# One running sum per group on GpSimd, weighted sums two by two, and a max unit behind each pair of scores

### What is the reference?

```python
# x: (1, 2048, 512)
x = x + _layernorm(attn(_layernorm(x)))
x = x + _layernorm(ffn(_layernorm(x)))
# attn: q, k, v from x @ w_attn.T; rotary q, k
scores = jnp.einsum('bhqd,bkd->bhqk', q, k) * HEAD_DIM ** (-0.5)
attn = jax.nn.softmax(scores, axis=-1)
out = jnp.einsum('bhqk,bkd->bhqd', attn, v)   # then @ w_out.T
# ffn: x @ (weight * scale_weight[:, None]).T + bias
```

### What was edited?

Before, each group has four sums of four chunks and four totals. After, GpSimd adds ten of a group's sixteen chunks, one behind the other, into one running sum; six chunks are first added onto others by accumulating DMAs inside `probs` (`PAIRS`), and TensorE does one total per group, in step 6 of the next group. The last group keeps four sums and four totals. The weighted sums, one in nearly every step before, between the two pairs of scores, stand two by two at the end of every even step. Of the two max units of a step the first now stands behind the first pair of scores and the second behind the second pair; before, both stood behind the second pair. The steps in which the result of the group before is taken, inverted, scaled and split move with the total.

```diff
@@ -51,26 +51,31 @@
+PAIRS = [(1, 3), (4, 5), (6, 7), (9, 10), (11, 12), (13, 14)]
+ADDED = [0, 2, 1, 4, 8, 6, 9, 11, 15, 13]
+ADDS = len(ADDED) - 1
+SECOND = {b: i for i, (a, b) in enumerate(PAIRS)}
+assert sorted(ADDED + list(SECOND)) == list(range(KC))
 SET = 4
-SUMS = KC // SET
-PV_OLD = {0: [14], 1: [15]}
-PV_NEW = {3: [0, 1], **{c: [c - 2] for c in range(4, KC)}}
-TOTAL_OLD = {2: [2], 3: [3]}
-TOTAL_NEW = {9: [0], 12: [1]}
+SETS = KC // SET
+TOTAL_STEP = 6
+LAST_TOTALS = {14: [0, 1]}
 PACE = [2] * KC
 FIRST_PACE = [3, 3, 3, 3, 3, 3, 3, 3, 3, 3, 2]
 MAX_END = 10
 TURN_STEP = 12
-TAKE_STEP = 2
-INVERT_STEPS = [3, 4, 5, 6]
-SCALE_STEP = 7
-SPLIT_STEP = 8
+TAKE_STEP = 1
+INVERT_STEPS = [7, 8, 9, 10]
+SCALE_STEP = 11
+SPLIT_STEP = 12
 PIECES = len(INVERT_STEPS)
 PIECE = QB // PIECES
-LATE_SLOTS = 2
+LATE_SLOTS = 1
 assert sum(PACE) == UNITS and sum(FIRST_PACE) == UNITS and len(FIRST_PACE) == MAX_END + 1
...
@@ -457,30 +462,54 @@
             pool.wait_ge(wout_split, 2)
             pool.wait_ge(q_turned, TILES)
-            def sum_pair(g, i):
-                pool.wait_ge(pv_done, g * KC + SET * i + 1)
-                pool.wait_ge(exp_done, HG * (g * KC + SET * i + 2))
-                nc.gpsimd.dma_start(probs[:, ring(g, SET * i), :], probs[:, ring(g, SET * i + 1), :],
+            def add_pair(g, i):
+                a, b = PAIRS[i]
+                pool.wait_ge(pv_done, g * KC + a + 1)
+                pool.wait_ge(exp_done, HG * (g * KC + b + 1))
+                nc.gpsimd.dma_start(probs[:, ring(g, a), :], probs[:, ring(g, b), :],
                                     accum_op=ALU.add).then_inc(pair_summed[i], 16)
-            def sum_set(g, i):
-                at = chunk_sum[:, i % 2, :]
-                pool.wait_ge(exp_done, HG * (g * KC + SET * i + 4))
-                wait(pool, den_done, g * SUMS + i - 1)
-                nc.gpsimd.tensor_tensor(at, probs[:, ring(g, SET * i + 2), :], probs[:, ring(g, SET * i + 3), :],
-                                        ALU.add).then_inc(half_summed, 1)
-                pool.wait_ge(half_summed, g * SUMS + i + 1)
-                pool.wait_ge(pair_summed[i], 16 * (g + 1))
-                nc.gpsimd.tensor_tensor(at, at, probs[:, ring(g, SET * i), :], ALU.add).then_inc(set_summed, 1)
+            def wait_chunk(g, c):
+                pool.wait_ge(exp_done, HG * (g * KC + c + 1))
+                for i, (a, b) in enumerate(PAIRS):
+                    if c == a:
+                        pool.wait_ge(pair_summed[i], 16 * (g + 1))
+            def sum_first(g):
+                wait(pool, den_done, g - 1)
+                wait_chunk(g, ADDED[0])
+                wait_chunk(g, ADDED[1])
+                nc.gpsimd.tensor_tensor(chunk_sum[:, g % 2, :], probs[:, ring(g, ADDED[0]), :],
+                                        probs[:, ring(g, ADDED[1]), :], ALU.add).then_inc(added, 1)
+            def sum_next(g, k):
+                wait_chunk(g, ADDED[k])
+                pool.wait_ge(added, g * ADDS + k - 1)
+                nc.gpsimd.tensor_tensor(chunk_sum[:, g % 2, :], chunk_sum[:, g % 2, :],
+                                        probs[:, ring(g, ADDED[k]), :], ALU.add).then_inc(added, 1)
             for g in range(NG - 1):
-                for i in range(SUMS):
-                    sum_pair(g, i)
-                    sum_set(g, i)
-            for i in range(0, SUMS, 2):
-                sum_last(pool, nc.gpsimd, i, half_summed, (NG - 1) * SUMS + i, set_summed)
+                add_pair(g, 0)
+                sum_first(g)
+                add_pair(g, 1)
+                sum_next(g, 2)
+                add_pair(g, 2)
+                sum_next(g, 3)
+                sum_next(g, 4)
+                add_pair(g, 3)
+                sum_next(g, 5)
+                add_pair(g, 4)
+                sum_next(g, 6)
+                add_pair(g, 5)
+                sum_next(g, 7)
+                sum_next(g, 8)
+                sum_next(g, 9)
+            for i in range(0, SETS, 2):
+                sum_last(pool, nc.gpsimd, i, set_part_summed, set_summed)
             def slots(j):
                 for u in range(4):
@@ -577,12 +606,12 @@
                 wait(act, pv_done, n - PRING + 1)
                 if n >= PRING:
                     g, c = divmod(n - PRING, KC)
-                    if g == NG - 1 or c % SET == 0:
-                        wait_set(act, g, c // SET)
-                    elif c % SET == 1:
-                        act.wait_ge(pair_summed[c // SET], 16 * (g + 1))
+                    if g == NG - 1:
+                        wait_set(act, c // SET)
+                    elif c in SECOND:
+                        act.wait_ge(pair_summed[SECOND[c]], 16 * (g + 1))
                     else:
-                        act.wait_ge(half_summed, g * SUMS + c // SET + 1)
+                        act.wait_ge(added, g * ADDS + max(ADDED.index(c), 1))
             for g in range(NG):
                 for c in range(KC):
@@ -740,7 +769,7 @@
             def invert(g, i):
                 part = den_ps[:, i * PIECE:(i + 1) * PIECE]
-                dve.wait_ge(den_done, (g + 1) * SUMS)
+                dve.wait_ge(den_done, g + 1 if g < NG - 1 else g + SETS)
                 nc.vector.reciprocal(part, part).then_inc(den_inv, 1)
             def scale_att(g):
...
@@ -929,15 +958,24 @@
                                             start=(c == 0), stop=(c == KC - 1))
                 last.then_inc(pv_done, 1)
-            def total(g, i):
-                if i == 0:
-                    wait(pe, att_ready, 2 * g)
-                wait_set(pe, g, i)
+            def total(g):
+                wait(pe, att_ready, 2 * g)
+                pe.wait_ge(added, (g + 1) * ADDS)
                 for h in range(HG):
                     last = nc.tensor.matmul(den_ps[h * D:(h + 1) * D, :], ones[:],
-                                            chunk_sum[:, i % 2, h * QB:(h + 1) * QB],
-                                            start=(i == 0), stop=(i == SUMS - 1))
+                                            chunk_sum[:, g % 2, h * QB:(h + 1) * QB], start=True, stop=True)
+                last.then_inc(den_done, 1)
+            def total_last(i):
+                if i == 0:
+                    pe.wait_ge(att_ready, 2 * (NG - 1))
+                wait_set(pe, i)
+                for h in range(HG):
+                    last = nc.tensor.matmul(den_ps[h * D:(h + 1) * D, :], ones[:],
+                                            chunk_sum[:, (NG - 1 + i) % 2, h * QB:(h + 1) * QB],
+                                            start=(i == 0), stop=(i == SETS - 1))
                 last.then_inc(den_done, 1)
             for k in range(EARLY_UNITS, UNITS):
@@ -955,33 +993,26 @@
                     late = len(slots) - LATE_SLOTS
                     scores(g, c, 0)
                     scores(g, c, 1)
-                    for n, to, k in slots[:late] if late > 0 else []:
-                        if k is not None:
-                            fill_slot(n, to, k)
-                    for k in PV_OLD.get(c, []):
-                        if g > 0:
-                            weighted_sum(g - 1, k)
-                    for k in PV_NEW.get(c, []):
-                        weighted_sum(g, k)
-                    for i in TOTAL_OLD.get(c, []):
-                        if g > 0:
-                            total(g - 1, i)
-                    for i in TOTAL_NEW.get(c, []):
-                        total(g, i)
-                    for n, to, k in slots[:late] if late > 0 else []:
-                        if k is None:
-                            fill_slot(n, to, k)
+                    for n, to, k in slots[:max(late, 0)]:
+                        fill_slot(n, to, k)
                     scores(g, c, 2)
                     scores(g, c, 3)
-                    for n, to, k in slots[late:] if late > 0 else slots:
+                    for n, to, k in slots[max(late, 0):]:
                         fill_slot(n, to, k)
-            for chunks in PV_OLD.values():
-                for k in chunks:
-                    weighted_sum(NG - 1, k)
-            for sums in TOTAL_OLD.values():
-                for i in sums:
-                    total(NG - 1, i)
+                    if c % 2 == 0:
+                        for n in (g * KC + c - 2, g * KC + c - 1):
+                            if n >= 0:
+                                weighted_sum(n // KC, n % KC)
+                        if g > 0 and c == TOTAL_STEP:
+                            total(g - 1)
+                        if g == NG - 1:
+                            for i in LAST_TOTALS.get(c, []):
+                                total_last(i)
+            weighted_sum(NG - 1, KC - 2)
+            weighted_sum(NG - 1, KC - 1)
+            for i in range(2, SETS):
+                total_last(i)
             pe.wait_ge(wout_split, 2)
```

(23 more changed lines are left out.)

### What did one profiled run look like?

The page is one execution under the profiler, slowest core; times in us unless marked ns, Lnnn a source line. Parts: engine busy times, 40 slices in busy tenths (PEclk is TensorE's granted clock), DMA queues, the critical chain, the costliest instruction groups (busy, mean ns, idle before and its releaser), DMA issues.

```text
span 1104.1 us, 15458 instructions
## 1 busy us (share of the span) xinstructions
PE 1049.5 (95%) x5600; PEld 574.5 (52%) x5600; DVE 855.3 (77%) x1051; ACT 677.0 (61%) x1241; POOL 708.3 (64%) x262
## 2 busy tenths in 40 slices
PE   5998799999999999999999999999999998788994
PEld 5994444454444445445445445455454443237883
DVE  5989787878787878787878888787878781557874
ACT  4641256666667666666666666666666666645663
POOL 1344056777777777777777777777777777643442
PEclk9995599999999999999999999999999999999998
DMA  4260034444434444444343434454444333045531
GB/s 145 63 176 5 1 77 87 96 94 89 103 79 106 86 101 97 101 96 104 80 106 77 105 77 105 85 108 92 105 91 106 78 77 77 1 124 168 167 113 47
DMA packets 45108, 102.04 MB, mean 92 GB/s; under 512 B 6000, under 2 KB 23024, under 8 KB 37360
## 3 DMA queue, kind: packets, MB, share of 16 engines
q0 software_dynamic: 8640, 62.92, 28.3%
q1 hardware_dynamic: 36400, 38.23, 12.0%
HBM read 12.78 MB, written 4.19 MB: 15 GB/s over the span
## 4 chain that ended last, share of the span: by engine, by line
PE 84%; DVE 6%; issue 5%; POOL 2%; ACT 1%; DMA 1%; SPq 0%; POOLq 0%; ACTq 0%; DVEq 0%
PE s_ps L918 25%; PE o_ps L927 22%; PE mx_ps L846 20%; PE mx_ps L833 9%; PE den_ps L938 5%; DVE max_part L670 3%; DVE max_part L691 1%; PE s_ps L823 1%; POOL o_t L499 1%; DVE chunk_sum L331 1%; PE o_ps L823 1%; PE mx_ps L918 1%; DMA x_in<-x 1%; POOL chunk_sum L331 0%; POOL chunk_sum L334 0%
## 5 line engine op out<-in xcount | busy, mean ns | idle before, releaser
L606 ACT ACTIVATE probs<-s_ps 128x512 f32<-128x512 f32 x960 | 520.9, 594 | 269.0 <-PE s_ps L918 267.5
L691 DVE TENSOR_REDUCE max_part<-mx_ps 128x1 f32<-128x1024 f32 x480 | 563.5, 1216 | 125.8 <-PE mx_ps L846 121.7
L472 POOL TENSOR_TENSOR chunk_sum<-probs 128x2048 f32<-128x2048 f32 x60 | 274.6, 4577 | 161.2 <-ACT probs L606 161.2
L918 PE MATMUL s_ps<-q_op,k_op 98*128 98x512 f32 x980 | 348.0, 436 | 5.9 <-DMA q_op<-neg_lo 3.2
L918 PEld LDWEIGHTS s_ps<-q_op,k_op 98*128 98x128 f32 x980 | 166.2, 189 | 262.2 <-ACT probs L606 224.3
L846 PE MATMUL mx_ps<-k_op,q_op 96*128 96x512 f32 x1004 | 289.7, 409 | 3.5 <-DVE max_part L691 2.7
L476 POOL TENSOR_TENSOR chunk_sum<-chunk_sum,probs 128x2048 f32<-128x2048 f32 x60 | 275.4, 4591 | 9.1 <-DMA probs<-probs 5.0
L927 PE MATMUL o_ps<-probs,v_sb 128*32 128x512 f32 x2048 | 270.2, 605 | 0.8 <-ACT o_sb L567 0.7
L846 PEld LDWEIGHTS mx_ps<-k_op,q_op 96*128 96x128 f32 x1004 | 190.8, 194 | 63.4 <-DVE max_part L670 11.0
L464 POOL DMA_DIRECT2D probs<-probs x60 | 52.2, 871 | 75.9 <-PE o_ps L927 75.9
L744 DVE RECIPROCAL den_ps<-den_ps 128x128 f32<-128x128 f32 x64 | 60.5, 953 | 40.0 <-PE den_ps L938 40.0
(11 more groups left out here) (83 smaller groups left out, 802.6 us busy)
## 6 DMA issues: line engine op xcount, KB each, us to landing
probs<-probs POOLq DMA_DIRECT2D x60, 1024.0 KB, 7.2
q_op<-q_hi SPq DMA_DIRECT2D x128, 64.0 KB, 2.0
x_in<-x SPq DMA_DIRECT2D x16, 256.0 KB, 2.7
q_op<-q_lo SPq DMA_DIRECT2D x64, 64.0 KB, 2.0
att_t<-q_hi SPq DMA_DIRECT2D x16, 256.0 KB, 3.3
att_t<-q_lo SPq DMA_DIRECT2D x16, 256.0 KB, 3.4
xe_in<-x SPq DMA_DIRECT2D x16, 256.0 KB, 2.8
out<-o_t SPq DMA_DIRECT2D x16, 256.0 KB, 2.4
```

The costliest lines, as they stand in the source:

```text
L472: nc.gpsimd.tensor_tensor(at, probs[:, ring(g, SET * i + 2), :], probs[:, ring(g, SET * i + 3), :], ALU.add).then_inc(half_summed, 1)
L606: nc.scalar.activation(probs[:, n % PRING, i * QB:(i + 1) * QB], s_ps[:, i % 2, :], ACT.Exp, scale=SCALE).then_inc(exp_done, 1)
L691: nc.vector.tensor_reduce(part_of(g, k), slot_room(n), AX.X, ALU.max).then_inc(slot_emptied, 1)
L918: nc.tensor.matmul(dst, k_op[:, c * P:(c + 1) * P], q_op[:, b, h, :], start=True, stop=True).then_inc(qk_done, 1)
```

### What were the times without the change?

| | us |
|---|---|
| median of 3 runs (lowest to highest) | 1105.64 (1105.49 to 1105.89) |
| the profiled execution, its own time | 1105.89 |
| the profiled execution, span of the trace | 1104.1 |
| TensorE (PE) busy | 1049.5 (95%) |
| VectorE (DVE) busy | 855.3 (77%) |
| GpSimd (POOL) busy | 708.3 (64%) |
| ScalarE (ACT) busy | 677.0 (61%) |

### Faster or slower?

The edit cost 8.5% of the run time.

The changed kernel took 1198.85 us (median of 4 runs, 1197.69 to 1200.9) against 1105.61 us, a ratio of 1.0845 with a 95% interval of 1.0826 to 1.0864. The time is slower, as forecast, but by 93 us where 63 were forecast, and it lies 9 us above the range.

The account below looks back on a forecast made before the run. TensorE sets the pace before; after, the wait of scores for exponentials in two rooms does. Two steps take 7.0 us, a group 57.2 against 53; 4.2 x 15 groups = 63 us more gives 1169 us, range 1125 to 1190.

Parts of the forecast that it names:

- The cycle: Two steps before the last group: three gaps between score pairs of 1.35 us and one of 2.95, 7.0 us against 6.2.
- the ring: Score, exponential, score through the two rooms of s_ps: said to close in 1.35 us, whatever TensorE has left to do.
- Three of four totals gone: TensorE, each group before the last: one total instead of four, 2.7 us of TensorE less per group.
- Half of the switches between scores and weighted sums gone, perhaps 0.15 us each: TensorE, groups before the last: half of these changes of work go, about 1.2 us per group if TensorE stays full.
- the main sum: Time of a group before the last: 8 x 7.0 + 0.9 + 0.3 = 57.2 us against 53, 4.2 us more.
- 0.3 for the turned maxima: TensorE, once per group: transposing the next group's finished maxima was said to add 0.3 us to the group.
- The last group: I leave it as it is: The last group, without max units and with three score rooms, was left unchanged in the forecast, adding nothing to the difference.
- 15 groups: All groups before the last were each said to lose 4.2 us, 63 us together.
- hollow: Said of three of four gaps between score pairs in two steps: one max unit only, 0.46 us, with no weighted sum.

### Why the direction was right and the size was not

**The main cause.** The change is slower because weighted sums in blocks of two leave three of every four gaps between pairs of scores without enough work to cover an exponential, while only two score rooms exist. Two steps take 6.97 us instead of 6.20; over 8 such cycles in a group that is 6.2 us. With TensorE's old order put back (one weighted sum per step between the pairs, both max units behind the second pair) and all else as changed, the kernel took 1094.8 us instead of 1198.9; with the new order but half-length exponentials it took 1099.2 us, while the same half exponentials brought the old order only 10 us. Which of the two, the blocks of two or the max unit moved between the pairs, does more was not separated.

**The cycle: the mechanism right, the closeness of the sum partly luck.** The forecast was three gaps of 1.35 us and one of 2.95, 7.0 us in all; measured were 1.26, 1.30, 1.18 and 3.23, 6.97 in all. The three gaps are 0.31 us shorter than said: from the load of a score to the next exponential pass 0.53 us (519.52 to 520.05), where 0.7 was taken from a row in which the score still stood behind a max unit. So the ring closes in 0.05 + 0.53 + 0.60 = 1.18 us, not 1.35. The fourth is 0.28 us longer, since the exponential that delays the last pair also delays the block behind it. The two errors cancel.

**Three of four totals gone: right.** Four blocks of about 0.9 us in a group became one that adds 0.85 us. With the old order on TensorE put back, this half of the change made a group 1.4 us shorter than before, not the 2.6 that three totals are worth: the steps moved with the total took the rest, among them the step of the turned maxima and the one behind it, 3.72 and 3.27 us instead of 3.10.

**Half of the switches between scores and weighted sums gone, perhaps 0.15 us each: no gain came of it, but it did not enter the main sum.** A block of two does save 0.14 us (1.86 us to the next scores instead of twice 1.00). But with the exponentials halved, so that the ring hardly holds TensorE, two steps take 6.15 us in the new order and 6.12 in the old: the rest of the cycle gives it back.

**"0.3 for the turned maxima": the step of the group's sum that failed.** The cycle that holds them is 1.47 us longer than the others, about 1.2 us more than said, 16 us over 14 groups. VectorE does its work in the order that the kernel gives. There it waits for ScalarE to round the finished result before it splits it, and the turned maxima and max units stand behind the split, in two rooms of which TensorE soon needs one: it idles 0.50 and 0.67 us. The turned maxima alone cost 0.53 us: that is what their cycle is over in the kernel before with only the new order, where the split stands four steps earlier and its cycle is no longer than the others. The rest, 0.94 us, goes with the split, which the change moved into the same step and the forecast did not price there. Moving the split on by one step did not take this away: the kernel took 1194.3 us, and 0.54 us stayed with the turn while 0.78 went with the split. Whether another step would is open.

**"The last group: I leave it as it is", at no cost in the sum: the second step that failed.** The stretch from the last turned maxima to the end grew from 182.7 to 195.5 us. The total, moved to step 6, pushed the inversion and the split to steps 7 to 12; the last group's first two totals must wait for that and moved to step 14; the two sum rooms come free so late that GpSimd idles 17.0 us and TensorE then 13.0 us. With the old order on TensorE put back, this stretch was still 193.2 us long and TensorE waited there 12.3 us for GpSimd, so most of it comes with the moved totals and not with the order. An earlier place for these totals was not tried.

**"15 groups": one too many.** In most steps of the first group stand three max units, and TensorE waits for VectorE's maxima in both kernels (0.2 to 0.4 us at a time), so its gaps are mostly not hollow. That group did not lose 4.2 us, it got 2.3 us shorter.

**Not forecast: the clock.** In 4 of 14 groups TensorE's granted clock fell from 2.4 to 1.2 GHz for some microseconds behind the idle times of the turned maxima. These groups are 1.6 to 1.9 us longer than the usual one, and that is nearly all of the 6.6 us by which the 14 exceed 14 usual ones.

**The sum again.** From the first group to the second -2.3 us; 14 x 5.39 = 75.5 us of longer groups; 6.6 us, nearly all of it lower clock; 12.8 us from the last turned maxima to the end; -0.2 at the start. That is the 92.4 us between the two spans. The forecast was 63 us for 15 groups at 4.2. Against it stand about 17 us more in the 14 usual groups, which is the turned maxima, then the clock and the last group, less 6.5 us in the first group.

### What carries over to other kernels?

Where two engines hand tiles back and forth through two rooms, count the time round the ring (issue, produce, consume, release) and the work that stands in each single gap. Work moved out of a gap that only just covered the ring is lost there, even if the total of work falls. When a step such as a total moves, follow it through the waits that hang on it to the last iteration, where nothing follows to hide them.

### What did the runs show of the hardware?

An exponential of 128 x 512 out of PSUM took 0.596 us and one of 128 x 256 took 0.38: (0.596 - 0.38) / 256 = 0.84 ns per column, and about 0.17 us that do not depend on the length. A pair issued back to back takes 1.08 us, so the second ends only 0.49 us behind the first. The Trainium skill ("ScalarE: Activation LUTs", Rules for kernel authors) gives about 0.83 ns per element and about 0.3 us for each instruction whose bias is a pointer operand. The rate agrees with these runs; the kernel gives its exponentials a number as scale and no bias, so their smaller fixed part is not the page's case.

TensorE's granted clock, 1.00 before in every window from 150 to 950 us, fell to 0.83 in a ten-microsecond window of the changed kernel, right behind two idle times of 0.49 and 0.69 us. The usual group has almost the same idle times, 0.50 and 0.67 us, without a fall; what tells the two apart was not found.
